# Expert rows transposed, first-block scores as one float32 product in one bank, and new orders with their own first and last head

### What does this kernel compute?

```python
xn = layernorm(x)                                    # x: 2 x 512 x 512
q, k, v = xn @ Wq.T, xn @ Wk.T, xn @ Wv.T            # 32, 8 and 8 heads of 128
q, k = q * cos + rot_half(q) * sin, k * cos + rot_half(k) * sin
attn = softmax(where(causal, q @ k.T / sqrt(128), -inf)) @ v @ Wo.T
scores = softmax(xn @ router_w + router_b) + router_bias
gate = top 2 of the 16 scores, within the best 2 of 4 groups
y = sum_e gate[:, e] * ((silu(xn @ ew1[e] + eb1[e]) * (xn @ ew2[e] + eb2[e])) @ ew3[e] + eb3[e])
z = (silu(xn @ sw1 + sb1) * (xn @ sw2 + sb2)) @ sw3 + sb3
return x + attn + y + z
```

### What was edited?

- The scores of query block 0 are one plain float32 matmul of 128 columns per head from `q_first` and `k_first`, instead of three fp32r ones of 256 columns; all four heads use one bank and one signal (11 bank uses per sequence instead of 12). The sums that make the turned queries are cut in two operations, and ScalarE makes one more copy of the keys' first block.
- The expert's up product puts the hidden dimension on the partitions: 8 matmuls of 128 columns instead of 4 of 256, a bias per partition, and no transpose and copy of the hidden tile.
- Values and output projection begin with the high parts and wait for the low part before their last matmul.
- The router's logits take two matmuls per chunk instead of three. The first stage is reordered, and 30 transposes of the identity stand ahead of it.
- The first and the last head have lists of their own on every engine, and the loop's lists are new. The last head takes the second sequence's blocks as 3, 2, 1, 0 and uses two banks in turn for their output projection.

```diff
-S_BANKS, MOE_BANK, PROJ_BANK, OUT_BANK, PT_BANKS, OT_BANK = (0, 1), 2, 3, 4, (5, 6), 7
+S_BANKS, MOE_BANK, PROJ_BANK, OUT_BANKS, PT_BANKS, OT_BANK = (0, 1), 2, 3, (4, 3), (5, 6), 7
 FIRST_Q_BANKS, FIRST_KV_BANKS, FIRST_KT_BANK = (0, 1, 4, 5), (2, 3), 6
-LAST_OUT_BANK = 3
-SHARE = [((0, 1), (2, 3)), ((0, 1), (2, 3)), ((0,), (1,), (2,), (3,)), ((0,), (1,), (2,), (3,))]
-USES = 12
-USE0 = [0, 2, 4, 8]
-TRS = 10
-TR0 = [0, 1, 3, 6]
+SHARE = [((0, 1, 2, 3),), ((0, 1), (2, 3)), ((0,), (1,), (2,), (3,)), ((0,), (1,), (2,), (3,))]
+USES, TRS = 11, 10
+LAST_ORDER = (3, 2, 1, 0)
...
+def order_of(g, b):
+    return LAST_ORDER if isinstance(g, int) and (g, b) == (KV - 1, 1) else tuple(range(TB))
+def nth(g, b, i):
+    return order_of(g, b).index(i)
+def use0(g, b, i):
+    return sum(len(SHARE[k]) for k in order_of(g, b)[:nth(g, b, i)])
+def tr0(g, b, i):
+    return sum(k + 1 for k in order_of(g, b)[:nth(g, b, i)])
+def out_bank(g, b, i):
+    return OUT_BANKS[nth(g, b, i) % 2] if isinstance(g, int) and (g, b) == (KV - 1, 1) else OUT_BANKS[0]
+def stat(b, i, h, n=1):
+    col = G * (TB * b + i) + h
+    return slice(col, col + n)
+def part(i, k):
+    col = 512 // len(SHARE[i][0]) * k
+    return slice(col, col + P * (i + 1))
...
-        act_in = sb("act_in", [P, 2, P])
+        half_in = sb("half_in", [P, P])
+        gated = sb("gated", [P, P])
         sig = sb("sig", [P, P])
         hT = sb("hT", [P, P])
-        eb12 = sb("eb12", [P, 2, P])
+        eb12 = sb("eb12", [P, 2])
...
+        q_first = sb("q_first", [P, B, G, P])
+        k_first = sb("k_first", [P, B, P])
+        q_hi = sb("q_hi", [P, B, G, T - P], F32R)
+        q_lo = sb("q_lo", [P, B, G, T - P], F32R)
...
-                nc.gpsimd.tensor_tensor(rot[:, 0, :], rot[:, 0, :], rot[:, 1, :], ALU.add).then_inc(q_summed, 1)
+                nc.gpsimd.tensor_tensor(q_first[:, b, h, :], rot[:, 0, 0:P], rot[:, 1, 0:P], ALU.add)
+                nc.gpsimd.tensor_tensor(rot[:, 0, P:T], rot[:, 0, P:T], rot[:, 1, P:T], ALU.add).then_inc(q_summed, 1)
...
+            pool.wait_ge(xn_dve, 2)
+            for m in range(2):
+                pool.wait_ge(ew_hi_ok, m + 1)
+                nc.gpsimd.tensor_tensor(ew_lo[:, 0, m, :], eraw[:, 0, m * D:(m + 1) * D], ew_hi[:, 0, m, :].bitcast(F32),
+                                        ALU.subtract).then_inc(ew_split, 1)
...
+                nc.scalar.activation(k_first[:, b, :], bank[at][:, 0:P], ACT.Copy)
                 nc.scalar.activation(kT_hi[:, b, :], bank[at][:, :], ACT.Copy).then_inc(kT_hi_ok, 1)
...
-                act.wait_ge(act_in_ok, k + 1)
-                wait_count(act, eh_ok, k)
-                nc.scalar.activation(sig[:, :], act_in[:, 0, :], ACT.Tanh, scale=0.5).then_inc(tanh_ok, 1)
-            def copy_hT(k):
-                if no_tile(k):
-                    return
-                act.wait_ge(hT_psum, k + 1)
-                wait_count(act, edown_psum, k)
-                nc.scalar.activation(hT[:, :], bank[MOE_BANK][:, 2 * P:3 * P], ACT.Copy).then_inc(hT_ok, 1)
...
-                nc.vector.tensor_tensor(act_in[:, :, :], bank[MOE_BANK][:, 0:2 * P].rearrange("p (m n) -> p m n", m=2),
-                                        eb12[:, :, :], ALU.add).then_inc(act_in_ok, 1)
+                nc.vector.tensor_scalar(half_in[:, :], bank[MOE_BANK][:, 0:P], eb12[:, 0:1], 0.5, ALU.add, ALU.mult)\
+                    .then_inc(half_ok, 1)
             def expert_product(k):
                 if no_tile(k):
                     return
-                dve.wait_ge(act_in_ok, k + 1)
-                nc.vector.scalar_tensor_tensor(act_in[:, 1, :], act_in[:, 0, :], 0.5, act_in[:, 1, :],
-                                               ALU.mult, ALU.mult).then_inc(lin_ok, 1)
+                dve.wait_ge(half_ok, k + 1)
+                nc.vector.scalar_tensor_tensor(gated[:, :], bank[MOE_BANK][:, P:2 * P], eb12[:, 1:2], half_in[:, :],
+                                               ALU.add, ALU.mult).then_inc(gated_up, 1)
             def expert_hidden(k):
                 if no_tile(k):
                     return
-                dve.wait_ge(lin_ok, k + 1)
+                dve.wait_ge(gated_up, k + 1)
                 dve.wait_ge(tanh_ok, k + 1)
-                nc.vector.scalar_tensor_tensor(act_in[:, 0, :], sig[:, :], 1.0, act_in[:, 1, :],
-                                               ALU.add, ALU.mult).then_inc(eh_ok, 1)
+                nc.vector.scalar_tensor_tensor(hT[:, :], sig[:, :], 1.0, gated[:, :], ALU.add, ALU.mult).then_inc(hT_ok, 1)
...
-                        last = product(bank[LT_BANKS[b]][0:E, :],
-                                       [(rw_hi[:, c, :], rw_lo[:, c, :], xT_hi[:, c, span], xT_lo[:, c, span])],
-                                       c == 0, c == HC - 1)
+                        nc.tensor.matmul(dst[0:2 * E, :], rw_parts[:, c].rearrange("p k e -> p (k e)"), xT_hi[:, c, span],
+                                         start=c == 0, stop=False)
+                        last = nc.tensor.matmul(dst[0:E, :], rw_parts[:, c, 0, :], xT_lo[:, c, span],
+                                                start=False, stop=c == HC - 1)
...
+            for k in range(30):
+                nc.tensor.transpose(bank[UP_BANKS[0]][:, 0:P], ident[:, :], ident[:, :])
             transpose_rows(0)
             up(0)
-            transpose_rows(1)
+            up(1)
             logits_by_expert()
-            up(1)
+            up(2)
             logits_by_token()
-            up(2)
             up(3)
             down(0)
             down(1)
...
             def scores(g, b, i, m):
-                use, width = USE0[i] + m, max(256, P * (i + 1))
-                if i == 0 and m == 0:
+                use, width = use0(g, b, i) + m, P * (i + 1)
+                if nth(g, b, i) == 0 and m == 0:
                     pe.wait_ge(kT_split, count(1, g, b, 1))
                 if i == 0:
+                    pe.wait_ge(q_summed, count(4, g, b, SHARE[i][m][-1] + 1))
+                if i == [k for k in order_of(g, b) if k][0]:
                     pe.wait_ge(q_split, count(4, g, b, SHARE[i][m][-1] + 1))
                 wait_count(pe, exps_ok, count(USES, g, b, use - 1))
-                cols = slice(i * P, (i + 1) * P)
+                cols = slice((i - 1) * P, i * P)
                 for k, h in enumerate(SHARE[i][m]):
-                    s = bank[S_BANKS[use % 2]]
-                    last = product(s[:, 256 * k:256 * k + width],
-                                   [(q_hi[:, b, h, cols], q_lo[:, b, h, cols], kT_hi[:, b, 0:width], kT_lo[:, b, 0:width])])
+                    s = bank[S_BANKS[(use + b) % 2]][:, part(i, k)]
+                    if i == 0:
+                        last = nc.tensor.matmul(s, q_first[:, b, h, :], k_first[:, b, :], start=True, stop=True)
+                    else:
+                        last = product(s, [(q_hi[:, b, h, cols], q_lo[:, b, h, cols],
+                                            kT_hi[:, b, 0:width], kT_lo[:, b, 0:width])])
                 last.then_inc(s_psum, 1)
...
-                pe.wait_ge(pT_split, count(TRS, g, b, n + 1))
+                n = tr0(g, b, i) + j
+                pe.wait_ge(pT_hi_ok, count(TRS, g, b, n + 1))
                 if j == 0:
-                    wait_count(pe, oT_split, count(4, g, b, i))
+                    wait_count(pe, oT_split, count(4, g, b, nth(g, b, i)))
                 a_hi, a_lo, c_hi, c_lo = v_hi[:, b, j, :], v_lo[:, b, j, :], pT_hi[:, n % 2, :], pT_lo[:, n % 2, :]
                 nc.tensor.matmul(bank[OT_BANK][:, :], a_lo, c_hi, start=j == 0, stop=False)
-                nc.tensor.matmul(bank[OT_BANK][:, :], a_hi, c_lo, start=False, stop=False)
-                nc.tensor.matmul(bank[OT_BANK][:, :], a_hi, c_hi, start=False, stop=j == i).then_inc(pv_done, 1)
-            def project_out(pg, pb, pi, h, at=None):
+                nc.tensor.matmul(bank[OT_BANK][:, :], a_hi, c_hi, start=False, stop=False)
+                pe.wait_ge(pT_split, count(TRS, g, b, n + 1))
+                nc.tensor.matmul(bank[OT_BANK][:, :], a_hi, c_lo, start=False, stop=j == i).then_inc(pv_done, 1)
+            def project_out(pg, pb, pi, h):
                 if no_head(pg):
                     return
                 if (pb, pi) == (0, 0):
                     pe.wait_ge(wo_split, 4 * pg + (h + 1))
+                n = nth(pg, pb, pi)
+                dst, k = bank[out_bank(pg, pb, pi)][:, :], n % 2
                 if h == 0:
-                    pe.wait_ge(oT_split, count(4, pg, pb, pi + 1))
-                    if at is None:
-                        wait_count(pe, o_added, count(4, pg, pb, pi))
-                dst, k = bank[OUT_BANK if at is None else at][:, :], pi % 2
-                nc.tensor.matmul(dst, oT_lo[:, k, h], wo_hi[:, h, :], start=h == 0, stop=False)
-                nc.tensor.matmul(dst, oT_hi[:, k, h], wo_lo[:, h, :], start=False, stop=False)
```

(255 more changed lines are left out.)

1290 lines of the change are left out of this document (930 added, 360 removed).

### What did one profiled run look like?

How to read it: one execution, slowest core, us unless ns; L and a number is a source line. 1 busy time by engine, 2 the same in 40 slices (tenths; PEclk the granted TensorE clock), 3 DMA queues, 4 the chain that set the end, 5 groups by cost and what they waited for, 6 DMA issues and landing times.

```text
span 954.0 us, 16733 instructions
## 1 busy us (share of the span) xinstructions
PE 917.8 (96%) x4945; PEld 771.3 (81%) x4945; DVE 667.5 (70%) x1555; ACT 381.3 (40%) x1003; POOL 390.4 (41%) x510
## 2 busy tenths in 40 slices
PE   4998799999999999999999999999999999999986
PEld 4677688888888888888888888888888888888864
DVE  7568976577576876758665775767767586657884
ACT  3413343344343533344333443435333443334542
POOL 7700666435332435325342353324353253423471
PEclk9999899999999999999999999999999999999999
DMA  9700320333321532315232333215424152321160
GB/s 339 274 1 25 109 89 1 127 105 128 119 81 39 165 116 82 103 56 154 71 118 69 105 126 121 77 40 160 119 82 104 55 154 71 113 75 56 42 191 33
DMA packets 52015, 97.70 MB, mean 102 GB/s; under 512 B 5904, under 2 KB 17808, under 8 KB 51984
## 3 DMA queue, kind: packets, MB, share of 16 engines
q1 hardware_dynamic: 49424, 88.94, 30.3%
q0 software_dynamic: 2560, 8.39, 2.7%
HBM read 74.76 MB, written 22.54 MB: 102 GB/s over the span
## 4 chain that ended last, share of the span: by engine, by line
PE 84%; DVE 10%; issue 3%; ACT 1%; POOL 1%; DMA 0%; SPq 0%; DVEq 0%; POOLq 0%; ACTq 0%
PE bank L1311 8%; PE bank L1312 7%; PE bank L1313 7%; PE bank L1477 7%; PE bank L1505 6%; PE bank L1542 6%; PE bank L1507 6%; PE bank L1421 6%; PE bank L1506 6%; PE bank L1423 6%; PE bank L1422 5%; PE bank L1490 3%; PE bank L1492 3%; PE bank L1491 3%; PE bank L1559 3%
## 5 line engine op out<-in xcount | busy, mean ns | idle before, releaser
L488 POOL TENSOR_SCALAR prob<-prob,rsum 128x128 f32<-128x128 f32 (+3 forms) x256 | 138.2, 558 | 306.0 <-DVE rsum L1054 305.8
L659 ACT ACTIVATE pT_hi<-bank 128x512 fp32r<-128x512 f32 x160 | 94.6, 599 | 182.6 <-PE bank L1477 116.2
L640 ACT ACTIVATE prob<-bank,nmax 128x128 f32<-128x128 f32 (+3 forms) x256 | 133.1, 525 | 51.5 <-DVE nmax L1048 49.7
L454 POOL TENSOR_TENSOR rot<-rot 128x512 f32<-128x512 f32 x60 | 77.3, 1288 | 169.6 <-DVE rot L1004 169.6
L1048 DVE CUSTOM_DVE_ANT_0 bank<-bank,causal 128x128 f32<-128x128 f32 (+3 forms) x256 | 122.0, 503 | 31.5 <-PE bank L1313 30.1
L1075 DVE TENSOR_TENSOR pT_lo<-bank,pT_hi 128x512 fp32r<-128x512 f32 x160 | 107.8, 683 | 47.3 <-ACT pT_hi L659 45.0
L1421 PE MATMUL bank<-xT_hi,wq_lo 128*128 128x512 f32 x256 | 109.9, 429 | 6.1 <-DVE v_lo L1032 6.1
L1505 PE MATMUL bank<-wo_hi,oT_lo 128*128 128x512 f32 x256 | 109.3, 427 | 3.2 <-DVE oT_lo L1060 2.8
L1423 PE MATMUL bank<-xT_hi,wq_hi 128*128 128x512 f32 x256 | 101.5, 396 | 0.0
L1422 PE MATMUL bank<-xT_lo,wq_hi 128*128 128x512 f32 x256 | 101.4, 396 | 0.0
L1507 PE MATMUL bank<-wo_hi,oT_hi 128*128 128x512 f32 x256 | 100.8, 394 | 0.0
(11 more groups left out here) (190 smaller groups left out, 2013.3 us busy)
## 6 DMA issues: line engine op xcount, KB each, us to landing
w_raw<-w SPq DMA_DIRECT2D x31, 512.0 KB, 3.9
wq_raw<-wq SPq DMA_DIRECT2D x32, 256.0 KB, 3.5
wo_raw<-wo SPq DMA_DIRECT2D x32, 256.0 KB, 3.0
xg<-x_slots SPq DMA_DIRECT2D x31, 256.0 KB, 2.7
eb<-b SPq DMA_DIRECT2D x31, 256.0 KB, 4.3
w_raw<-w SPq DMA_DIRECT2D x31, 256.0 KB, 4.0
y_slots<-moe_y SPq DMA_DIRECT2D x31, 256.0 KB, 3.2
x_slots<-pairs SPq DMA_DIRECT2D x3, 2048.0 KB, 17.0
```

Source lines behind the costliest of these rows:

```text
L488: last = nc.gpsimd.tensor_scalar(row, row, rsum[:, G * i + h:G * i + h + 1], 1.0, ALU.mult, ALU.mult)
L640: last = nc.scalar.activation(prob[i % 2][:, h, 0:P * (i + 1)], bank[S_BANKS[use % 2]][:, 256 * k:256 * k + P * (i + 1)], ACT.Exp, bias=nm ...
```

### What were the times without the change?

| | |
|---|---|
| median of 3 runs | 960.31 us (959.21 to 962.65) |
| profiled execution, its own time | 955.97 us |
| its span | 954.0 us |
| TensorE busy | 917.8 us, 96% of the span |
| its weight loads | 771.3 us, 81% |
| VectorE, ScalarE, GpSimd busy | 667.5, 381.3, 390.4 us |
| granted TensorE clock, mean | 0.992 |
| share of the chain that ended last | TensorE 84%, VectorE 10%, issue 3% |

### What was expected?

TensorE's work was taken to set the time, with idle time at both ends second. About 11 us of work plus 3 us at the end and 2 in the first head, 16 off 960.3, gave 944.5 us, between 937 and 953.

### Did it help?

The kernel now needs 1.6% less time.

The kernel after takes 945.46 us (943.63 to 946.84), the kernel before 960.36 us: a ratio of 0.9838, 95% interval 0.9822 to 0.9854, or 14.9 us less. The profiled execution took 946.24 us, its span is 944.5 us.

A forecast was written before the change was run, and what follows sets the result against it.

The forecast's parts named there:

- TensorE work that is gone: Whole kernel: shorter first-block scores, hidden-tile transposes and logits passes, less a slower up product, save about 11 us.
- 3 at the end: Kernel's end: finishing with the shortest block leaves fewer serial steps, taking 3 of 7.6 us idle.
- 2 in the first head: First head's stretch: its own order and earlier rank products take 2 of 9.9 us idle.
- eight matmuls less in the logits: Router's logits: eight 512-column passes go, 1.8 us saved.
- The first-block scores: Query block 0: one plain float32 product replaces three 256-column passes, 0.12 us less on each of 64, 7.5 us.
- The expert rows: Experts: 31 hidden-tile transposes go, 3.4 us saved; twice as many half-width up-product instructions lose 1 to 2 us.
- the step that missed: Loop heads: all saved TensorE work shows as time, about 1.2 us a head.
- the way to 973 us: Engine lists: new order opens 3 us of waits in each of eight heads, ends gain nothing; slower 0.05.
- the rival cause: Loop, bias follow-up: the keys' longer ScalarE chain makes the wait, so TensorE's stays, 944 to 946.5 us; no chance given.

### Why the total came out right, and which of its terms did not

The prediction said 944.5 us (937 to 953) and 945.46 was measured. It took 16 us off the time: 11 as TensorE work that is gone, 3 at the end, 2 in the first head. That TensorE's work sets the time was right; that the total came out so near is partly luck, because errors of opposite sign met: about 5 us too much in the loop and up to 2 in the first head, against 2.5 too little in the first stage and 2 to 3 that the spread of the medians covers.

**What the gain of 14.9 us is made of.** The two cuts of TensorE work, put into the kernel before with its old lists, give 6.8 us (953.4 against 960.2). With the old first stage put back into the kernel after, the time is 949.8, so the new first stage gives 4.3. The rest is read from spans: against the kernel with the two cuts alone, the kernel after reaches the loop 6.1 us earlier, needs 2.7 us less behind the loop, and 1.8 us more in it. These sum to 13.8 us; the last microsecond isn't placed. The numbers are rough: the interval of the 6.8 is 4.3 to 9.3 us, the 4.3 is 3.0 when each kernel is compared with the kernel before of its own series, and each span is that of one execution. So the main cause is less work on an engine that has no slack: 6.8 us from the two cuts, and an estimated 1.8 us of the first stage's 4.3 from eight matmuls less in the logits (8 times 0.23 us between starts). Beside it stand better filled ends, about 7 us, less the 1.8 us that the new loop gives back. What the new loop lists and the high parts first are worth by themselves was not measured.

**The first-block scores.** The prediction priced them at 7.5 us, as 64 products 0.12 us shorter. Alone, on the old lists, they gave 5.5 us, and a loop head went from 111.3 to 110.5 us. The price per product was right, two records 0.11 us apart instead of three 0.12 apart. The eight records of four products in the kernel after, and the start of what follows:

```profile
287.59 1.05 PE L2006 MATMUL bank<-k_first,q_first 128*128 128x128 f32 x8
288.48 0.60 PE L2081 MATMUL bank<-ident,xg 128*128 128x128 f32 x4
```

Part of it was lost in a new short wait: in five heads TensorE now waits 1.8 us for VectorE's turning of the queries, where in the kernel before it was idle for 0.4 us. The rest of the gap, 5.5 against 7.5 us, is within the spread.

**The expert rows.** The prediction said 3.4 us less for the hidden tile's transposes and 1 to 2 us more for the up product in 16 short records instead of 8 long ones. Together with the scores the rows gave 1.3 us more than the scores alone, and a loop head stayed at 110.5 to 110.6 us. The 1.3 us agrees with the net of 1.4 to 2.4, but with a spread of about 2.5 us it can't be told from nothing.

**The loop: the step that missed.** The prediction let all of the saved work, about 1.2 us a head, show in the loop's six heads. In the kernel after a loop head is only 0.3 us shorter (111.29 to 111.01), and TensorE is idle for 6.9 us of the loop. The cause is the place of one small load: the expert's bias, 1 KB, is issued behind 1.25 MB of weights and rows and lands 5.1 to 6.0 us later in each of the six heads; VectorE stands 13.3 us for it over six heads; the low part of the keys is next on its list, and TensorE stands 6.3 us for that. With that one load issued earlier, ahead of the large ones, the wait is gone from both engines, a loop head takes 109.8 us, and the kernel 940.2 us instead of 945.5: 5.3 us, about all that the loop had missed. The prediction had named new waits in the loop as the way to 973 us, at 3 us a head; they came at 6.9 us in six heads. Without the late bias a head of the new loop is 0.7 us shorter than one of the old lists with the same two cuts (109.8 against 110.6).

The longer way of the keys through ScalarE, which makes one more copy of 0.28 us ahead of the high part, was the rival cause. It stands in the faster kernel unchanged, and TensorE no longer waits there.

**The first stage.** The prediction counted 1.8 us for eight matmuls less in the logits. The stage gives 4.3: the idle time at its start was put at nothing. Part of that shows in the timeline: before, VectorE's short chain for the scale of the rows ran while GpSimd split the first weights, and one operation on 128x4 took 1.25 us. VectorE first, then GpSimd, in the kernel before:

```profile
7.86 0.15 DVE L827 TENSOR_TENSOR lnt<-lnt 128x4 f32<-128x4 f32 x1
8.04 1.25 DVE L828 TENSOR_TENSOR lnt<-lnt 128x4 f32<-128x4 f32 x1
9.33 0.55 DVE L829 SCALAR_TENSOR_TENSOR lnt<-lnt 128x4 f32<-128x4 f32 x1
...
9.99 1.96 DVE L833 TENSOR_SCALAR xn<-y,mv,lnt 128x512 f32<-128x512 f32 x2
```

```profile
8.01 1.26 POOL L422 TENSOR_TENSOR ew_lo<-eraw,ew_hi 128x512 fp32r<-128x512 f32 x1
...
9.95 1.26 POOL L422 TENSOR_TENSOR ew_lo<-eraw,ew_hi 128x512 fp32r<-128x512 f32 x1
```

In the kernel after the high parts come from ScalarE, GpSimd waits until VectorE has scaled its rows, the same two small operations take 0.16 us each, and the scaling of two blocks of rows 1.00 us instead of 1.96:

```profile
8.62 0.16 DVE L1139 TENSOR_TENSOR lnt<-lnt 128x4 f32<-128x4 f32 x1
8.82 0.16 DVE L1140 SCALAR_TENSOR_TENSOR lnt<-lnt 128x4 f32<-128x4 f32 x1
...
9.10 1.00 DVE L1144 TENSOR_SCALAR xn<-y,mv,lnt 128x512 f32<-128x512 f32 x2
```

That is 1.5 us in the two small operations and 1.0 in the scaling; the first transposes of rows start at 10.15 us instead of 12.10. The slow operation of 1.25 us has two inputs in SBUF and ends at 9.29 us, 0.02 us after GpSimd's, which began 0.03 us before it. The Trainium skill, SBUF — State Buffer, SBUF: two separate sides, says that a VectorE instruction with two SBUF inputs and a GpSimd instruction that reads SBUF lock one pair of ports in turn, each for its whole length; the trace agrees with that rule for this operation. How much of the 4.3 us this is was not measured by itself, and whether GpSimd's new place alone would give it neither. The 30 transposes ahead are no part of it: without them the time is 944.9 us.

**The ends.** The prediction took 3 us for the last head's reversed order and 2 for the first head. Against the kernel with the two cuts alone the spans give 2.7 us behind the loop. TensorE's idle time in the last 24 us falls from 7.6 us before to 5.0:

```profile
920.50:944.50 24.00, 19.05 (x90) 14.46 (x90) 15.59 (x30) 5.71 (x16) 6.00 (x10) 0.99 0.24 82
```

The first head's 2 us are not shown. With the old first stage put back, and the first head's own list kept, the loop begins at 180.19 us, with the old lists and the same two cuts at 180.34: by the traces its list is worth 0.2 us, and by the medians at most what the first stage leaves of the 6.1, 1.8 us. The reversed order leaves one short chain at the end instead of four transposes, four splits and four products. It can't be had by the loop's list: with that in the last head too, in rising order, the kernel took 982.2 us, as the adds of the gathered rows then hold VectorE for 12.0 us and TensorE waits 19.2 us behind it for one exponential.

**The two profiled executions** have spans that differ by 9.5 us only, where the medians differ by 14.9: that of the kernel before was 4.4 us faster than its median. Part of it is the beginning, which varies from execution to execution: in four kernels with the same first stage the first transposes of rows start at 11.74, 12.10 (the kernel before), 13.03 and 13.41 us. The other 3 us were not found. In other executions of the kernel before the time goes with the mean granted clock, 957.0 and 957.3 us at 0.994 and 0.995 and 963.1 at 0.987, but this one had 0.992. So the stages of this account are compared with the kernel that has the two cuts alone, whose profiled execution took its median.

### What carries over to other kernels?

On an engine that is busy for 99.9% of a loop, count the work that goes by distances between starts, and then look on the other engines' lists for the one wait that the shorter loop exposes: here a 1 KB load issued behind 1.25 MB cost 5.3 us, and the cut of the experts' work gave 1.3. Small loads that a vector engine needs in the middle of its list belong ahead of the large ones. The first and the last step of a pipeline have other work to fill them than the middle ones: let each have its own list, and time the change by stages, since a list made for the middle can cost 37 us at the end. When stages of two kernels are compared, cut both at the same place in the loop's lists, and see that the counts of matmuls agree.

### What did the runs show of the hardware?

- A plain float32 matmul of 128 columns shows as two records 0.11 us apart, against 0.12 us for one fp32r pass of 256 columns; so such a product takes 0.22 us, against 0.36 for three fp32r passes of twice its width.
- Thirty transposes of the identity from 2.58 to 9.03 us did not keep the clock up afterwards: in that execution the granted clock was 0.51, the lower of the two levels, from 12.00 to 15.50 us, after TensorE had stood 1.12 and 0.82 us for the rows. Columns as in the stretches above; kernel after:

```profile
2.00:9.00 7.00, 6.42 (x30) 6.21 (x30) 4.06 (x14) 0.47 (x3) 1.50 (x5) 1.00 0.97 315
9.00:12.00 3.00, 1.05 (x8) 0.79 (x8) 2.27 (x5) 2.47 (x5) 1.82 (x2) 1.00 1.07 375
12.00:15.50 3.50, 3.50 (x15) 3.17 (x14) 2.76 (x5) 2.17 (x4) 2.93 (x4) 0.51 1.05 378
15.50:18.00 2.50, 2.50 (x12) 2.00 (x11) 2.43 (x7) 0.00 (x0) 2.42 (x4) 1.00 1.04 390
```

- In the kernel with the bias issued earlier, which has the same transposes ahead and where TensorE stood 1.06 and 0.20 us for the rows, the first 512-column passes start 0.22 to 0.31 us apart at once, instead of 0.41 to 0.57, and the first of them at 12.46 us instead of 13.70. Of that lead of 1.2 us, 0.8 is left at the logits (29.64 against 30.44 us), as the second batch of row transposes then stands 1.1 us for its rows. Without the 30 transposes the logits begin at 29.96.
- A load of 1 KB lands with the large ones issued just ahead of it: 434.47 us, 0.2 us after the last of them, which is 5.3 us from its issue behind 1.25 MB, against 1.9 us in the median of 31.
